# VectorE masks head by head, and TensorE transposes a slot's first probabilities ahead of its first projection

### What does this kernel compute?

```python
xn = layernorm(x)                                     # (32, 256, 128)
# attention
Q = einsum('hmd,bsm->bshd', W_Q, xn) + b_Q            # K and V alike, 16 heads of 64
QK = where(causal, -inf, einsum('bqhd,bkhd->bhqk', Q, K))
soft = softmax(QK / sqrt(64), axis=-1)
attn = einsum('bhqk,bkhd->bqhd', soft, V)
a = einsum('em,bqe->bqm', W_O, attn.reshape(32, 256, 1024)) + b_O
# tree
gate = sigmoid((xn @ Wq.T) @ routers.T)               # 255 gates a token
leaf_prob = product over 8 levels of (1 - g) or g     # 256 leaves a token
f = (leaf_prob @ leaf_values) @ Wout_w.T + Wout_b
out = x + a + f
```

### What does the change do?

On TensorE, the transposes of the slot's first older pair come ahead of the first projection, and in slots with n = 0 the transposed output and then the transposed leaves come ahead of it too. Two waits on `v_kept` go or apply to the first row alone. On VectorE, `mask_scores` takes one head a call; the low part of `ps_x` (`split_attended(.., 1)`) is taken ahead of the fourth head, and the rounding of the other bank and the reciprocals come later. ScalarE keeps both of its transposed halves after the exponentials of the second pair's first head. GpSimd makes the branches first and four of the tree's levels ahead of the second scaling.

```diff
--- before.py
+++ after.py
@@ -429,8 +429,8 @@
             def gate_logits(b, turn):
                 if b == 0:
                     pe.wait_ge(rw_split, 1)
-
-                wait(pe, v_kept, QUADS * b + 2, turn, QUADS)
+                    pe.wait_ge(v_kept, 2)
+
                 wait(pe, at_split, 2 * (QUADS * b + 1 - V_LAG) + 1, turn, 2 * QUADS)
                 for t in range(QT):
                     c = slice(t * P, (t + 1) * P)
@@ -441,7 +441,6 @@
             def transpose_leaves(b, turn):
                 wait(pe, leaf_made, b + 1, turn, 1)
 
-                wait(pe, v_kept, min(QUADS * (b + 1) + 1, SLOTS), turn, QUADS)
                 wait(pe, at_split, 2 * (QUADS * (b + 1) - V_LAG) + 1, turn, 2 * QUADS)
                 for c in range(LC):
                     for t in range(QT):
@@ -500,14 +499,14 @@
                     scores(2 * q + 1, turn)
                 if is_quad(q - V_LAG):
                     attend(q - V_LAG, 1, turn)
+                if is_quad(q - T_LAG):
+                    transpose_probabilities(2 * (q - T_LAG), turn)
+                if n == 0 and is_row(b - 2):
+                    transpose_out(b - 2, turn)
+                if n == 0 and is_row(b - 1):
+                    transpose_leaves(b - 1, turn)
                 if is_quad(q + 1):
                     project(2 * q + 2, turn)
-                if is_quad(q - T_LAG):
-                    transpose_probabilities(2 * (q - T_LAG), turn)
-                if n == 0 and is_row(b - 1):
-                    transpose_leaves(b - 1, turn)
-                if n == 0 and is_row(b - 2):
-                    transpose_out(b - 2, turn)
                 if q == 0:
                     make_lw()
                     values(0, 0, None)
@@ -580,17 +579,17 @@
                 wait(dve, p_scaled, p - LBUF + 1, turn, PAIRS)
                 V.reciprocal(inv[p % LBUF][:], total[p % LBUF][:]).then_inc(inv_made, 1)
 
-            def mask_scores(p, turn):
-                wait(dve, pt_done[1], p - PBUF + 1, turn, PAIRS)
-                wait(dve, exp_done, p - LBUF + 1, turn, PAIRS)
-                wait(dve, s_done, 4 * (p + 1), turn, 4 * PAIRS)
-                dve.sem_inc(waits_over, 1)
-                for h in range(2):
-                    for t, (lo, hi) in enumerate(((0, P), (P, BLOCKS))):
-                        last = V.tensor_tensor_reduce(p_sb[p % PBUF][:, h, lo:hi], ps_s[p % 2][h][:, lo:hi],
-                                                      mask[:, lo:hi], 1.0, MASKED, ALU.add, ALU.min,
-                                                      low[p % LBUF][:, h, t:t + 1])
-                    last.then_inc(low_made[h], 1)
+            def mask_scores(p, h, turn):
+                if h == 0:
+                    wait(dve, pt_done[1], p - PBUF + 1, turn, PAIRS)
+                    wait(dve, exp_done, p - LBUF + 1, turn, PAIRS)
+                    wait(dve, s_done, 4 * (p + 1), turn, 4 * PAIRS)
+                    dve.sem_inc(waits_over, 1)
+                for t, (lo, hi) in enumerate(((0, P), (P, BLOCKS))):
+                    last = V.tensor_tensor_reduce(p_sb[p % PBUF][:, h, lo:hi], ps_s[p % 2][h][:, lo:hi],
+                                                  mask[:, lo:hi], 1.0, MASKED, ALU.add, ALU.min,
+                                                  low[p % LBUF][:, h, t:t + 1])
+                last.then_inc(low_made[h], 1)
 
             def row_stats(b, turn):
                 wait(dve, x_in[b % 2], 2 * 16 * (b // 2 + 1), turn, 16)
@@ -656,36 +655,39 @@
             def slot(q, turn):
                 b, n = q // QUADS, q % QUADS
                 if is_quad(q):
-                    mask_scores(2 * q, turn)
-                    mask_scores(2 * q + 1, turn)
+                    mask_scores(2 * q, 0, turn)
+                    mask_scores(2 * q, 1, turn)
+                    mask_scores(2 * q + 1, 0, turn)
                 if is_quad(q - V_LAG):
                     split_attended(q - V_LAG, 1, turn)
-                if is_quad(q - 1):
-                    invert_totals(2 * q - 1, turn)
-                if is_quad(q - V_LAG):
-                    round_attended(q - V_LAG, turn)
+                if is_quad(q):
+                    mask_scores(2 * q + 1, 1, turn)
                 if is_quad(q - T_LAG):
                     keep_transposed(2 * (q - T_LAG), turn)
                 if n == 0 and is_row(b - 2):
                     finish(b - 2, turn)
                 if n == 0 and is_row(b - 1):
                     split_leaves(b - 1, turn)
+                if is_quad(q - V_LAG):
+                    round_attended(q - V_LAG, turn)
+                if is_quad(q - 1):
+                    invert_totals(2 * q - 1, turn)
+                if n == 2 and is_row(b):
+                    keep_values(b, 3, turn)
                 if q == 0:
                     split_weights(wv_hi[:], wv_lo[:], wv_f[:], wv_rounded, wv_split)
                 if is_quad(q - V_LAG):
                     split_attended(q - V_LAG, 0, turn)
                 if q == 0:
                     keep_values(0, 0, None)
-                if n == 2 and is_row(b):
-                    keep_values(b, 3, turn)
                 if n == 3 and 0 < b + 1 < BATCH:
                     keep_values(b + 1, 0, turn)
                 if is_quad(q - T_LAG):
                     keep_transposed(2 * (q - T_LAG) + 1, turn)
+                if n == 2 and is_row(b + 1):
+                    split_xt(b + 1, turn)
                 if is_quad(q):
                     invert_totals(2 * q, turn)
-                if n == 2 and is_row(b + 1):
-                    split_xt(b + 1, turn)
                 if n < 2 and is_row(b):
                     keep_values(b, n + 1, turn)
                 if n == 0 and is_row(b + 1) and is_row(b):
@@ -798,13 +800,12 @@
                     round_leaves(b - 1, turn)
                 if is_quad(q + 1):
                     keep_projected(2 * q + 2, turn)
-                if is_quad(q - T_LAG):
-                    keep_transposed(2 * (q - T_LAG), turn)
                 if n == 1 and is_row(b):
                     gates(b, turn)
                 if is_quad(q):
                     exponentials(2 * q + 1, 0, turn)
                 if is_quad(q - T_LAG):
+                    keep_transposed(2 * (q - T_LAG), turn)
                     keep_transposed(2 * (q - T_LAG) + 1, turn)
                 if n == 2 and is_quad(q + 1):
                     keep_projected(2 * q + 3, turn)
@@ -907,18 +908,18 @@
 
             def slot(q, turn):
                 b, n = q // QUADS, q % QUADS
+                if n == 2 and is_row(b):
+                    branches(b, turn)
                 if is_quad(q - 1):
                     scale_probabilities(2 * q - 2, turn)
                 if n == 1 and is_row(b + 1):
                     reciprocal_deviation(b + 1, turn)
                 if n == 2 and is_row(b):
-                    branches(b, turn)
+                    tree_levels(b, range(1, 5), turn)
                 if is_quad(q - 1):
                     scale_probabilities(2 * q - 1, turn)
                 if n == 1 and is_row(b):
                     residual(b, turn)
-                if n == 2 and is_row(b):
-                    tree_levels(b, range(1, 5), turn)
                 if n == 3 and is_row(b):
                     tree_levels(b, range(5, DEPTH), turn)
```

### What did one profiled run look like?

The page is one execution under the profiler, slowest core; times in us unless marked ns, Lnnn a source line. Parts: engine busy times, 40 slices in busy tenths (PEclk is TensorE's granted clock), DMA queues, the critical chain, the costliest instruction groups (busy, mean ns, idle before and its releaser), DMA issues.

```text
span 1004.4 us, 43567 instructions
## 1 busy us (share of the span) xinstructions
PE 980.4 (98%) x14486; PEld 912.2 (91%) x14486; DVE 781.4 (78%) x3405; ACT 847.2 (84%) x3049; POOL 623.8 (62%) x909
## 2 busy tenths in 40 slices
PE   5799999999999999999999999999999999999997
PEld 4699999999999999999999999999999999999996
DVE  4788787888787887787878777878877877877864
ACT  4788888888888888888888888888888888888883
POOL 1566666666666666666666666666666666566663
PEclk9899999999999999999999999999999999999999
DMA  4000000000000000000000000000000000000000
GB/s 136 7 8 14 7 12 6 11 11 11 6 11 6 11 11 11 6 12 6 11 11 11 6 11 6 11 11 11 6 12 6 11 11 11 6 10 7 6 8 12
DMA packets 23504, 12.46 MB, mean 12 GB/s; under 512 B 4592, under 2 KB 22768, under 8 KB 23408
## 3 DMA queue, kind: packets, MB, share of 16 engines
q1 hardware_dynamic: 23408, 11.55, 4.8%
HBM read 7.35 MB, written 4.19 MB: 11 GB/s over the span
## 4 chain that ended last, share of the span: by engine, by line
PE 94%; DVE 2%; ACT 2%; issue 1%; DMA 1%; SPq 0%; DVEq 0%; ACTq 0%
PE ps_s L333 16%; PE ps_s L346 16%; PE ps_w L418 9%; PE ps_t L287 8%; PE ps_x L396 8%; PE ps_o L396 6%; PE ps_t L288 6%; PE ps_t L289 6%; PE ps_x L287 5%; PE ps_x L289 4%; PE ps_x L288 4%; PE ps_w L458 2%; PE ps_x L448 2%; ACT p_sb L753 1%; PE ps_w L426 1%
## 5 line engine op out<-in xcount | busy, mean ns | idle before, releaser
L863 POOL TENSOR_TENSOR p_sb<-p_sb,inv 128x256 f32<-128x256 f32 (+1 forms) x512 | 413.6, 829 | 341.0 <-DVE inv L581 341.0
L753 ACT ACTIVATE p_sb<-p_sb,low 128x128 f32<-128x128 f32 (+1 forms) x1024 | 456.0, 452 | 31.9 <-DVE low L590 30.8
L590 DVE CUSTOM_DVE_ANT_0 p_sb<-ps_s,mask 128x128 f32<-128x128 f32 (+1 forms) x1024 | 298.8, 352 | 118.5 <-PE ps_s L333 95.2
L346 PE MATMUL ps_s<-ident,p_sb 128*128 128x128 f32 x1536 | 209.3, 273 | 0.0
L333 PE MATMUL ps_s<-qk 64*64 64x256 f32 (+3 forms) x4096 | 200.3, 309 | 0.3 <-ACT qk L765 0.3
L753 ACT ACTIVATION_READ_ACCUMULATOR p_sb<-p_sb,low 128x1 f32 x1024 | 200.5, 196 | 0.0
L396 PE MATMUL ps_x<-pt_sb,v_sb 64*64 64x64 f32 (+2 forms) x2560 | 190.0, 271 | 1.7 <-DVE pt_sb L576 1.1
L396 PE MATMUL ps_o<-pt_sb,v_sb 64*64 64x64 f32 (+2 forms) x2560 | 188.4, 271 | 0.8 <-PE ps_o L396 0.8
L346 PEld LDWEIGHTS ps_s<-ident,p_sb 128*128 128x128 f32 x1536 | 173.9, 140 | 0.5 <-DVE low L590 0.2
L764 ACT ACTIVATE qk<-ps_t,nbq 128x256 f32<-128x256 f32 x256 | 119.7, 468 | 59.2 <-PE ps_t L289 57.9
L396 PEld LDWEIGHTS ps_x<-pt_sb,v_sb 64*64 64x64 f32 x2560 | 153.8, 133 | 10.2 <-issue 7.7
(11 more groups left out here) (89 smaller groups left out, 1766.4 us busy)
## 6 DMA issues: line engine op xcount, KB each, us to landing
xin<-in_x SPq DMA_DIRECT2D x64, 64.0 KB, 2.3
out<-res SPq DMA_DIRECT2D x64, 64.0 KB, 2.1
wqt<-in_wq_t SPq DMA_DIRECT2D x2, 256.0 KB, 3.2
wkt<-in_wk_t SPq DMA_DIRECT2D x2, 256.0 KB, 4.3
wv_f<-in_wv SPq DMA_DIRECT2D x1, 512.0 KB, 6.3
bv_b<-in_bv SPq DMA_DIRECT2D x1, 512.0 KB, 7.9
wo_f<-in_wo SPq DMA_DIRECT2D x1, 512.0 KB, 4.1
lvt<-in_leaf_values_t SPq DMA_DIRECT2D x1, 128.0 KB, 3.0
```

The costliest lines, as they stand in the source:

```text
L346: last = nc.tensor.transpose(ps_s[p % 2][h][:, n * P:(n + 1) * P], p_sb[p % PBUF][:, h, n * P:(n + 1) * P], ident[:])
L590: last = V.tensor_tensor_reduce(p_sb[p % PBUF][:, h, lo:hi], ps_s[p % 2][h][:, lo:hi], mask[:, lo:hi], 1.0, MASKED, ALU.add, ALU.min, low[ ...
L753: last = A.activation(p_sb[p % PBUF][:, h, lo:hi], p_sb[p % PBUF][:, h, lo:hi], ACT.Exp, bias=low[p % LBUF][:, h, t:t + 1], scale=-1.0, ac ...
L863: last = G.tensor_tensor(s[:, :, lo:hi], s[:, :, lo:hi], r[:, :, t:t + 1].to_broadcast([P, 2, hi - lo]), ALU.mult)
```

### How fast was the old version?

| | before |
|---|---|
| median of 3 runs | 1004.72 us |
| the profiled execution | 1006.19 us, span 1004.4 us |
| TensorE (PE) busy | 980.4 us, 98% |
| ScalarE (ACT) busy | 847.2 us, 84% |
| VectorE (DVE) busy | 781.4 us, 78% |
| GpSimd (POOL) busy | 623.8 us, 62% |
| mean granted TensorE clock | 0.995 |
| the chain that ended last | PE 94%, DVE 2%, ACT 2%, issue 1%, DMA 1% |

### What was predicted before the run?

TensorE, busy 98% of the span, was taken as the bound. Slots 1 to 3 win about 0.47 us a row, slot 0 loses 0.2 to 0.25: about 0.25 us over some 31 rows, 8 us, giving 997 us (989 to 1009).

### Did it help?

Run time went up by 1.1%.

The change makes the kernel slower: 1015.5 us (median of 4 runs, 1014.27 to 1016.58) against 1004.63 us for the kernel before in the same job, a ratio of 1.0109 (95% interval 1.0094 to 1.0124). That is 10.9 us more. The mean granted clock of TensorE was 0.995 in the profiled execution of the kernel before and 0.998 in that of the kernel after, so the clock is not the cause.

The account below looks back on a forecast made before the run.

Parts of the forecast that it names:

- TensorE sets the time and only its stops can be won: Whole kernel: TensorE is busy for 98% of the span, its work stays, and only its short stops can be won back.
- The low part of the shared bank taken ahead of the fourth head removes the stops of slots 1 and 3: Slots n = 1 and 3: ps_x comes free sooner, so stops of 0.13 and 0.14 us before the values vanish.
- the first way to a slower kernel: Slots 1 to 3: stops are a fixed transposes-to-values cost and stay, slot 0 loses 0.25 us; about 1012 us, slower 0.21.
- The forecast of 0.20 us for slot n = 2: Slot n = 2: VectorE takes ps_x's low part some 0.3 us earlier, so the values' 0.20 us wait vanishes.
- Slot 0 loses 0.2 to 0.25 us because the leaves are reached too early: Slot n = 0: leaves reached 0.5 us sooner, bank free 0.2 us sooner; stop grows 0.3 us, 0.1 us returns.
- The 0.80 us from which this term was worked out: Slot n = 0, kernel before: leaves' transposes come 0.80 us after the first transposes, read as 0.23 us too late.
- Delayed reciprocals, copies and scalings have a slot of slack and cost nothing: Work the change delays: reciprocals, copies and scalings have a slot of slack and should cost nothing.
- Transposes right behind the attention find their masks done: TensorE's moved transposes: assumed not to wait for masks; if they pay for an unfinished mask, about 1012 us, slower 0.21.
- The sum: Per row of the batch: about 0.47 us won, 0.2 to 0.25 us lost, about 0.25 us net; 8 us over some 31 rows.

### Why was the prediction wrong?

**The outcome and its cause.** A gain of 8 us was forecast, and the change costs 10.9 us (1004.63 to 1015.5 us). The cause is a collision that the reordering brought about in each row's third slot (n = 2). VectorE's two instructions that normalise the next row, which need 0.59 us together when GpSimd runs nothing beside them, ran against GpSimd's two branch instructions of 1.04 us (the first steps of its decision tree) and took 2.09 us instead of 1.32 us. The masks behind them began 2.01 us instead of 1.24 us after the slot's first scores. TensorE then stopped twice: at the transposes that write over the banks from which the masks read, and which had been moved 0.8 us nearer to them, and at the values, whose bank VectorE empties behind the masks. With the branches held back until the normalisation was over, and nothing else altered, the kernel took 992.3 us, beside 1005.19 us for the kernel before on the same chip; the third slot fell from 7.71 to 6.97 us.

**TensorE sets the time and only its stops can be won.** Right for the kernel before, and what was won or lost did show as shorter or longer stops of TensorE: its busy share fell from 98% to 95% with the same 14486 matmuls. But with these stops VectorE's normalisation and masks came onto the chain that ends last, of which TensorE holds 65% in the kernel after and 94% before.

**The low part of the shared bank taken ahead of the fourth head removes the stops of slots 1 and 3.** Right in kind and nearly in size: 0.13 and 0.14 us were forecast, 0.17 us was won in each. That these stops were a fixed cost of changing from one kind of work to the next, the first way to a slower kernel that was named, is thereby ruled out. The forecast of 0.20 us for slot n = 2 is borne out only where the collision is gone: with the branches held back that slot is 0.23 us shorter than before, while in the changed kernel the values still found their bank late, 0.97 us behind the projection and not 0.80 us.

**Slot 0 loses 0.2 to 0.25 us because the leaves are reached too early.** Right in kind, somewhat too large: slot 0 became 0.13 us longer. The stop ahead of the leaves grew about as forecast (0.69 us from the output's transposes, which need 0.22 us), but 0.20 us and not 0.1 us came back where the output projection no longer waits. The 0.80 us from which this term was worked out also runs from a matmul to a weight load; between starts of matmuls it is 0.83 us in that row and 0.76 us on average. With TensorE's order put back here (the projection first, then the leaves, then the output) the kernel took 1009.17 us, so this order costs about 6 us of the 1015.5 us.

**Delayed reciprocals, copies and scalings have a slot of slack and cost nothing.** This is the step that failed: a term put at nothing measured 0.74 us a row, some 23 us in all. TensorE indeed never waited for the scaled probabilities, but slack was counted only from producer to consumer. A delayed reciprocal also moves GpSimd's whole queue in time, and what runs beside it is then slowed. Moving one reciprocal of 0.17 us back behind the fourth masked head brought the normalisation down to 1.33 us and the kernel to 993.67 us. With only GpSimd's order put back, the late scalings, 1.61 us, ran beside the normalisation, which took 1.66 us, and the kernel took 1002.37 us: about 10 us more than without the collision.

**Transposes right behind the attention find their masks done.** This held in three slots out of four. That it might not hold was named, with about 1012 us, as one of two ways to a slower kernel, and in slot n = 2 it did not, though for a reason that was not named: the masks came late because the normalisation ahead of them was held up. In the new order masks that begin 1.25 us behind the first scores cost nothing, at 1.58 us the slot is 0.31 us longer and at 2.01 us 0.74 us. The 1.24 us of the kernel before would thus just have done; the collision took it away.

**The sum.** Won per row of the batch 0.17 and 0.17 us, lost 0.13 and 0.51 us, together 0.30 us lost, over 32 rows 9.6 us of the 10.9 us measured. Without the collision the same sum is 0.18 + 0.18 + 0.23 less 0.16, or 0.43 us won per row, some 13 us over 31 rows; the kernel with the branches held back won 12.9 us on 1005.19 us.

**The trace before showed the collision.** The normalisation instructions had a fastest time of 335 ns, a median of 352 and a slowest of 1077 ns for one and the same shape, in each row one short and one long, and the pair ended with GpSimd's first branch instruction. The Trainium skill (SBUF — State Buffer, section "Who interferes with whom") says that VectorE and GpSimd share a pair of ports in SBUF, that an instruction such as a `tensor_scalar` in a two-port mode and one of GpSimd exclude each other, and that the later one "fully blocks". The traces agree that the two exclude each other: 340 ns alone, 1077 ns as the median beside the branches, and the pair as long as the GpSimd instructions beside it. They agree less plainly on who waits. Where a branch instruction began 0.12 to 0.18 us behind a normalisation instruction, that one took its 0.34 us and the branch 1.05 to 1.11 us instead of 1.04 us; but where the two records begin within 0.02 us of each other, VectorE is held up whichever comes first. No run here shows in which mode the instruction ran.

Not shown is what TensorE's new order gives by itself, without VectorE's; no run separated the two.

### What carries over to other kernels?

When a reordering shifts an engine's queue, ask not only who waits for its results but what it will run beside: here an untouched pair of instructions that needs 0.59 us, and took 1.32 us before, took 2.09 us and cost 0.74 us a row, more than all that the change won (0.43 us a row). Look in the trace before for an instruction of one shape with two durations (335 and 1077 ns here), since that instruction is sensitive to its neighbour, and keep it apart from that neighbour with a wait on an engine that has time to spare. And measure the margin of each operand that a consumer is moved towards: masks 1.25 us behind their scores were free, masks 2.01 us behind them cost 0.74 us a row.

### What did the runs show of the hardware?

VectorE's `tensor_scalar` from SBUF to SBUF (128x128 f32) took 336 to 345 ns alone and 1077 ns as the median beside GpSimd's `tensor_tensor` of 1.04 us, not a little more but the whole of the other's duration. The GpSimd instructions that held it up did not become longer (1.04 us with and without overlap); those that began 0.12 to 0.18 us behind a running normalisation instruction did, by 0.01 to 0.07 us. The masks, which read one operand from PSUM and one from SBUF, are not held up: in the kernel after 553 of their 1024 instructions lie wholly beside GpSimd's, and none takes over 0.42 us, as without overlap. The record of an instruction held up in this way has no idle time ahead of it: it appears as busy. So VectorE's busy time rose from 781.4 to 813.3 us with no work added, 23.2 us of it in these 64 instructions (41.5 to 64.7 us).
